# Masks of all later groups counted in group 0 and tested by one branch of TensorE

**Profile.** How to read it: one execution, slowest core, us unless ns; L and a number is a source line. 1 busy time by engine, 2 the same in 40 slices (tenths; PEclk the granted TensorE clock), 3 DMA queues, 4 the chain that set the end, 5 groups by cost and what they waited for, 6 DMA issues and landing times.

```text
span 1209.0 us, 21393 instructions
## 1 busy us (share of the span) xinstructions
PE 887.2 (73%) x7624; PEld 713.5 (59%) x7624; DVE 675.5 (56%) x1378; ACT 419.5 (35%) x594; POOL 373.1 (31%) x288
## 2 busy tenths in 40 slices
PE   5177586897768884788748888488783888769587
PEld 4166365676556763577635766357663676657466
DVE  5166645576455852557526576267653566557462
ACT  3153241542424432334314443144340443434242
POOL 4421321434114340243302443024330443224111
PEclk9699786898988988889879898689997988989889
DMA  7961675815847159362594545754555716756431
GB/s 226 126 115 50 97 98 92 147 36 79 108 105 132 53 81 124 78 116 67 80 110 93 100 83 81 93 104 99 94 82 73 142 60 96 96 117 88 69 82 36
DMA packets 179381, 115.08 MB, mean 95 GB/s; under 512 B 15440, under 2 KB 175952, under 8 KB 179280
## 3 DMA queue, kind: packets, MB, share of 16 engines
q1 hardware_dynamic: 178128, 109.38, 54.6%
q0 software_dynamic: 1152, 4.19, 1.2%
HBM read 83.12 MB, written 29.36 MB: 93 GB/s over the span
## 4 chain that ended last, share of the span: by engine, by line
PE 30%; DMA 21%; DVE 19%; issue 15%; SPq 12%; POOL 2%; ACT 2%; DVEq 0%; ACTq 0%; POOLq 0%
DMA qs<-q_scr 11%; SPq L505 7%; PE ps L863 6%; PE ps L1070 5%; PE ps L349 5%; DMA c_raw<-ctxT 5%; DVE mneg L689 5%; PE ps L520 4%; PE ps L850 4%; DMA q_scr<-parts 3%; DVE xn L314 3%; SPq L794 2%; PE ps L625 2%; DVE stats L303 2%; PE ps L609 2%
## 5 line engine op out<-in xcount | busy, mean ns | idle before, releaser
L689 DVE TENSOR_REDUCE mneg<-ps 128x4 f32<-128x512 f32 x256 | 162.8, 685 | 208.3 <-PE ps L520 207.8
L520 PE MATMUL ps<-ks,qs 96*128 96x128 bf16 x1024 | 105.2, 253 | 173.2 <-issue 105.3
L520 PEld LDWEIGHTS ps<-ks,qs 96*128 96x128 bf16 x1024 | 72.3, 113 | 200.5 <-issue 124.5
L765 ACT ACTIVATE prob<-ps 128x1024 f32<-128x1024 f32 x128 | 131.0, 1024 | 96.3 <-PE ps L609 94.4
L1044 POOL TENSOR_TENSOR ew_lo<-ew_raw,ew_hi 128x512 fp32r<-128x512 f32 x64 | 92.0, 1438 | 174.8 <-ACT ew_hi L1039 174.6
L758 ACT ACTIVATE mrow<-ps 32x128 bf16<-32x128 bf16 x64 | 17.0, 266 | 312.1 <-PE ps L589 311.9
L464 POOL TENSOR_TENSOR parts<-pf,parts 128x1024 bf16<-128x1024 f32 x24 | 51.4, 2140 | 237.8 <-DVE parts L446 237.8
L609 PE MATMUL ps<-qs,ks 98*128 98x128 bf16 x1024 | 85.9, 231 | 19.5 <-DMA qs<-mrow 12.8
L625 PE MATMUL ps<-prob,v_sb 128*17 128x128 f32 x2048 | 88.8, 296 | 14.5 <-DVE pvs L703 14.5
L609 PEld LDWEIGHTS ps<-qs,ks 98*128 98x128 bf16 x1024 | 66.8, 104 | 32.4 <-issue 16.4
L899 DVE CAST h_hi<-pf 128x512 fp32r<-128x512 f32 x64 | 44.8, 700 | 61.0 <-ACT pf L886 61.0
(11 more groups left out here) (153 smaller groups left out, 2080.2 us busy)
## 6 DMA issues: line engine op xcount, KB each, us to landing
ks<-k_scr SPq DMA_DIRECT2D x192, 128.0 KB, 7.0
qs<-q_scr SPq DMA_DIRECT2D x192, 128.0 KB, 8.3
ew_raw<-e SPq DMA_DIRECT2D x128, 128.0 KB, 2.8
k_scr<-parts SPq DMA_DIRECT2D x48, 256.0 KB, 2.4
q_scr<-parts SPq DMA_DIRECT2D x48, 256.0 KB, 2.2
c_raw<-ctxT SPq DMA_DIRECT2D x8, 512.0 KB, 10.5
xa<-x SPq DMA_DIRECT2D x8, 512.0 KB, 12.0
out<-xr POOLq DMA_DIRECT2D x7, 512.0 KB, 10.1
```

The source lines that it names most:

```text
L520: mm = pe.matmul(ps[:, n // 4, (n % 4) * P:(n % 4 + 1) * P], qs[0:SR, h, rows], ks[0:SR, h, rows], start=(n % 4 == 0), stop=True, skip_gro ...
L689: dve.tensor_reduce(mneg[:, b % 2, u * UH + 4 * a:u * UH + 4 * (a + 1)], ps[:, a, :].rearrange("p (h k) -> p h k", k=P), AX.X, ALU.max, ne ...
L765: act.activation(prob[:, u, :], ps[:, 2 + 2 * u:4 + 2 * u, :], ACT.Exp).then_inc(s_exp, 1)
```

**Old kernel.**

| what | value |
|---|---|
| median of 3 runs | 1209.47 us (1205.37 to 1215.79) |
| span of the profiled execution | 1209.0 us |
| TensorE matmuls busy | 887.2 us (73%) |
| VectorE busy | 675.5 us (56%) |
| ScalarE busy | 419.5 us (35%) |
| GpSimd busy | 373.1 us (31%) |
| chain that ended last | PE 30%, DMA 21%, DVE 19%, issue 15%, SPq 12% |
| TensorE idle before L520, put down to "issue" | 105.3 us in 8 waits, the longest 17.8 us |

**Computes.**

```python
# x, ctx: (32, 128, 256); mask: (32, 128, 128)
scores = einsum('bhqd,bhkd->bhqk', q * scale, k)         # 16 heads of 16
scores = scores + ((1.0 - mask) * -10000.0)[:, None]     # first attention only
x = x + softmax(scores) @ v
x = x + ffn(layernorm(x))          # 256 -> 1024 -> 256, signs of weights times a mean
x = x + attention_1(layernorm(x), ctx, ctx) @ Wo.T + bo  # no mask
x = x + experts(x)                 # 8 experts, capacity 512 tokens, used in order of tokens
```

**Change tried.** The masks of groups 1 to 7 are loaded in group 0 into the two halves of `acc`, which is free there, and counted on VectorE into seven columns of `mcnts`: two behind attention 0, two ahead of the FFN, three behind it. At the end of group 0 TensorE sums all seven at once, VectorE adds them into one flag, and TensorE reads it once, ahead of group 1. TensorE's program is nested in branches: the first mask's flag, then the later masks' flag, then (in `ending`) the fill count, which is read ahead of the last expert and not behind it. On the unmasked side TensorE runs group 1, the loop over groups 2 to 6 and group 7 with no flag read; the masked sides hold the same groups with masked attention. The counting of a mask in each later group goes, and two waits of TensorE ahead of the output product become fewer (`s_max` where nothing is summed into that bank, `s_att` altogether, since the transposes wait for it one by one). The other engines keep their loops.

```diff
--- before.py
+++ after.py
@@ -108,7 +108,8 @@
         mparts = sb("mparts", [P, 3, GB, P], BF16)
         mdiff = sb("mdiff", [P, GB, P], BF16)
         mcnt = sb("mcnt", [P, 1])
-        mflag = sb("mflag", [1, 1], I32)
+        mcnts = sb("mcnts", [P, NG - 1])
+        mflag = sb("mflag", [1, 2], I32)
         mneg = sb("mneg", [P, 2, NH])
         mpack = sb("mpack", [P, 2, 2 * NH], BF16)
         mrow = sb("mrow", [2 * NH, 2, P], BF16)
...
@@ -538,29 +542,15 @@
                                start=False, stop=True, skip_group_check=True)
             return mm
 
-        def attention_tensor(pe, l, g):
-            v = 2 * g + l
-            if l == 1:
-                attention_products(pe, l, g, False)
-                return
-
-            pe.wait_ge(s_const, CONSTS)
-            if isinstance(g, int) and g == 0:
-                pe.wait_ge(s_mfl0, 1)
-            else:
-                pe.wait_ge(s_mfl, g)
-            flag = pe.value_load(mflag[0:1, 0:1], min_val=0, max_val=P * GT)
-            with pe.If(flag > 0):
-                attention_products(pe, l, g, True)
-                pe.nop()
-            with pe.Else():
-                attention_products(pe, l, g, False)
-                pe.nop()
-
-        def mask_count_tensor(pe, g):
-
-            pe.wait_ge(s_mcnt, g + 1)
+        def first_mask_tensor(pe):
+
+            pe.wait_ge(s_mcnt, 1)
             pe.matmul(ps[0:1, 1, 0:1], mcnt[:], ones[:, 0:1], start=True, stop=True).then_inc(s_mflmm, 1)
+
+        def later_masks_tensor(pe):
+
+            pe.wait_ge(s_ecnt, NG - 1)
+            pe.matmul(ps[0:1, 1, 0:NG - 1], ones[:, 0:1], mcnts[:], start=True, stop=True).then_inc(s_mflmm, 1)
 
         def transposed_out(pe, v, b):
             pe.wait_ge(s_pvc, GB * v + b + 1)
@@ -811,18 +801,41 @@
                 pool.tensor_tensor(xr[:, b], xa[:, b], att[:, b], ALU.add).then_inc(s_x1, 1)
 
 
-        def mask_vector(dve, g):
-            dve.wait_ge(s_mask, 16 * (g + 1))
-
-            dve.wait_ge(s_mflmm, g)
+        def first_mask_vector(dve):
+            dve.wait_ge(s_mask, 16)
             dve.tensor_scalar(mdiff[:], mask_raw[:], 1.0, 0.0, ALU.not_equal, ALU.add,
                               accum_out=mcnt[:]).then_inc(s_mcnt, 1)
 
-        def mask_flag_vector(dve, g):
-            dve.wait_ge(s_mflmm, g + 1)
-
-            first = isinstance(g, int) and g == 0
-            dve.tensor_copy(mflag[:], ps[0:1, 1, 0:1]).then_inc(s_mfl0 if first else s_mfl, 1)
+        def first_flag_vector(dve):
+            dve.wait_ge(s_mflmm, 1)
+            dve.tensor_copy(mflag[0:1, 0:1], ps[0:1, 1, 0:1]).then_inc(s_mfl0, 1)
+
+        def staged_mask(g):
+
+            return acc[:, 2 * (g % 2):2 * (g % 2) + 2, :].rearrange("p a (b k) -> p (a b) k", k=P)
+
+        def stage_mask_sync(sp, g):
+
+            if g <= 2:
+                sp.wait_ge(s_alpha, 1)
+            else:
+                sp.wait_ge(s_ecnt, g - 2)
+            sp.dma_start(staged_mask(g), mask_g[g]).then_inc(s_early[g % 2], 16)
+
+        def later_mask_vector(dve, g):
+            if g == 1:
+                dve.wait_ge(s_mcnt, 1)
+            else:
+                dve.wait_ge(s_ecnt, g - 1)
+            dve.wait_ge(s_early[g % 2], 16 * ((g + 1) // 2))
+            dve.tensor_scalar(mdiff[:], staged_mask(g), 1.0, 0.0, ALU.not_equal, ALU.add,
+                              accum_out=mcnts[:, g - 1:g]).then_inc(s_ecnt, 1)
+
+        def later_flag_vector(dve):
+            dve.wait_ge(s_mflmm, 2)
+            dve.tensor_reduce(mcnt[0:1, 0:1], ps[0:1, 1, 0:NG - 1], AX.X, ALU.add).then_inc(s_esum, 1)
+            dve.wait_ge(s_esum, 1)
+            dve.tensor_copy(mflag[0:1, 1:2], mcnt[0:1, 0:1]).then_inc(s_mfl, 1)
 
         def mask_pool(pool, g):
 
@@ -1297,6 +1310,9 @@
                 stack_load(sp, qs, q_scr[l], Q_PART, s_qs, query_split(l, g), 2 * g + l, halves)
 
             def body(g, last):
+                if not g_is_later(g):
+                    for m in (1, 2):
+                        stage_mask_sync(sp, m)
                 attention_sync(sp, 0, g)
                 store_k(1, g)
                 load_k(1, g)
@@ -1305,11 +1321,17 @@
                     sp.dma_start(c_raw[:], ctx_g[g + 1]).then_inc(s_ctx, 16)
                     sp.wait_ge(s_x1, GB * (g + 1))
                     sp.dma_start(xa[:], x_g[g + 1]).then_inc(s_x, 16)
-                    sp.wait_ge(s_mcnt, g + 1)
+                    if not g_is_later(g):
+                        for m in (3, 4):
+                            stage_mask_sync(sp, m)
+                        sp.wait_ge(s_mcnt, 1)
                     sp.wait_ge(s_mparts, g + 1)
                     sp.dma_start(mask_raw[:], mask_g[g + 1]).then_inc(s_mask, 16)
                 if g_is_later(g):
                     expert_sync(sp, g - 1, range(RING, IC))
+                if not g_is_later(g):
+                    for m in (5, 6, 7):
+                        stage_mask_sync(sp, m)
                 if not last:
                     store_k(0, g + 1)
                 store_q(sp, 1, g)
@@ -1528,7 +1550,7 @@
             part1_vector(dve, 0, 0)
             v_vector(dve, 0, 0, range(2, GB))
             ln_low(dve, 0, xT_hi, xT_lo)
-            mask_vector(dve, 0)
+            first_mask_vector(dve)
 
             dve.wait_ge(s_w1, 32)
             dve.tensor_reduce(alpha1[:, 0:IC // 2],
@@ -1538,10 +1560,13 @@
             dve.wait_ge(s_alpha, 1)
             dve.tensor_scalar(alpha1[:], alpha1[:], 1.0 / D, None, ALU.mult).then_inc(s_alpha, 1)
             part1_vector(dve, 1, 1)
-            mask_flag_vector(dve, 0)
+            first_flag_vector(dve)
 
             def body(g, last, column):
                 attention_vector(dve, 0, g)
+                if not g_is_later(g):
+                    later_mask_vector(dve, 1)
+                    later_mask_vector(dve, 2)
                 ln = ln_index(1, g)
                 if g_routes(g):
                     ln_low(dve, ln_index(3, 0), xm_hi, xm_lo)
@@ -1561,7 +1586,13 @@
                     dve.wait_ge(s_a2mm, 1)
                     dve.tensor_scalar(alpha2[:], ps[:, 5, 0:D], 1.0 / NI, None, ALU.mult).then_inc(s_alpha, 1)
                     dve.wait_ge(s_alpha, 3)
+                if not g_is_later(g):
+                    later_mask_vector(dve, 3)
+                    later_mask_vector(dve, 4)
                 ffn_vector(dve, g)
+                if not g_is_later(g):
+                    for m in (5, 6, 7):
+                        later_mask_vector(dve, m)
                 ln = ln_index(2, g)
                 dve.wait_ge(s_x2, 2 * (g + 1))
                 ln_stats(dve, xr, ln)
@@ -1592,13 +1623,13 @@
                     expert_low(dve, g - 1, 4)
                 query_split_vector(dve, g)
                 if not last:
-                    mask_vector(dve, g + 1)
                     ln_low(dve, ln, xT_hi, xT_lo)
                 if g_is_later(g):
                     expert_low(dve, g - 1, 5)
                 attention_vector(dve, 1, g, column)
                 if not last:
-                    mask_flag_vector(dve, g + 1)
+                    if not g_is_later(g):
+                        later_flag_vector(dve)
                     if g_routes(g):
                         router_count_vector(dve)
                 else:
@@ -1628,7 +1659,7 @@
             key_products(pe, 1, 0, 0, 2)
             key_products(pe, 1, 0, 1, 3)
             pe.wait_ge(s_pev, 2 * KC)
-            mask_count_tensor(pe, 0)
+            first_mask_tensor(pe)
             pe.wait_ge(s_xlo, KC)
             pe.wait_ge(s_ones, 1)
 
@@ -1642,8 +1673,8 @@
                 mm.then_inc(s_a2mm, 1)
                 pe.wait_ge(s_whi, 4)
 
-            def body(g, last):
-                attention_tensor(pe, 0, g)
+            def body(g, last, masked):
+                attention_products(pe, 0, g, masked)
                 pe.wait_ge(s_max, 2 * NU * (2 * g + 1))
                 pe.wait_ge(s_exp, NU * (2 * g + 1))
                 if g_routes(g):
@@ -1699,7 +1730,7 @@
                 if not last:
                     pe.wait_ge(s_pev, KC * (query_split(1, g) + 1))
                     q_tensor(pe, 0, g + 1, ln_index(0, g + 1))
-                attention_tensor(pe, 1, g)
+                attention_products(pe, 1, g, False)
                 if not last:
                     pe.wait_ge(s_exp, NU * (2 * g + 2) - 1)
                     key_products(pe, 1, g + 1, 0, 2)
@@ -1709,30 +1740,68 @@
                 transposed_out(pe, 2 * g + 1, GB - 1)
                 if not last:
                     key_products(pe, 1, g + 1, 1, 3)
-                    pe.wait_ge(s_max, 2 * NU * (2 * g + 2))
                     if g_routes(g):
+                        pe.wait_ge(s_max, 2 * NU * (2 * g + 2))
                         router_count_tensor(pe)
-                    mask_count_tensor(pe, g + 1)
+                    if not g_is_later(g):
+                        pe.wait_ge(s_max, 2 * NU * (2 * g + 2))
+                        later_masks_tensor(pe)
```

(71 more changed lines are left out.)

**Forecast.** TensorE was taken to set the pace where the change acts. Gains of 62 us and added costs of 28 us summed to -34, so 1175 us, 8 times in 10 between 1155 and 1194.

**After the run.** New time over old: 0.974, so faster.

The changed kernel takes 1179.72 us, the median of four runs (1176.27 to 1184.66), against 1211.99 us for the kernel before: a ratio of 0.974, 95% interval 0.970 to 0.978, so 2.6% faster. Medians are over all runs of a kernel; the ratios leave out two disturbed runs, one of 1590.87 us with the unmasked side first and one of 1201.40 us with groups 2 to 6 written out. The profiled executions are 1178.3 us after and 1209.0 us before, 30.7 us apart.

The account below looks back on a forecast made before the run.

Parts of the forecast that it names:

- the jump over the masked side: Ahead of each group's first scores on TensorE; removing it gains 5 us in group 1, 9 in 2, 36 in 3-6, 8 in 7.
- The loop's jump back: Groups 3 to 6: the first part of the idle stretch, 7.1 us from landing to flag read in group 3, stays.
- That nothing else holds TensorE up once the jump over the masked side is gone: Groups 1 to 7, ahead of first scores: the removed idle time counted as gained, with no term for a later wait.
- The jumps at the end: After TensorE's last work: leaving three nested branches at 5 to 8 us each, against one jump before, adds 13 us.
- the earlier read of the fill count: Ahead of the last expert: reading the fill count there adds 1 us.
- The longer group 0: Group 0, VectorE: masks 3 and 4 delay the FFN about 4 us, mask 7 about 8 more; +14 with counts and landing.
- The seven counts taken out of later groups: VectorE's chain in seven groups: the counts leave at 0.68 us each, gaining 4 us.
- The strongest way to slower: The 9 us behind the flag read are late queries, not the jump; nothing gained there, 1234 us; slower by over 1% 0.03.

**Why the prediction came out near, and where its steps failed.**

The forecast was 1175 us, 34 us less than the 1209.47 us measured before; the changed kernel takes 1179.72 us, and its profiled execution is 30.7 us shorter. The total was close partly by luck: a wait for loads that the forecast didn't have cost 20.5 us, while 13.7 us forecast for the end and 4.6 of the 14 us forecast for group 0 did not come, and these misses nearly cancelled. Another 4 us forecast for the counts were not gained. The change gained because TensorE no longer jumps over masked attention in each group.

**The main cause, the jump over the masked side: right.** In the kernel before, TensorE's program held a masked and an unmasked attention for every group, the masked one first, and TensorE jumped over it each time. Its sequencer's record of that branch lasts 7.4 to 11.0 us, in which the engine gets nothing; the branch that falls through in the changed kernel lasts 0.07 us. The idle time ahead of the first scores of groups 1 to 7 fell from 97.3 to 39.6 us, 57.7 us less, where the forecast had 5 + 9 + 36 + 8 = 58 (by group it was 7.0, 10.6, 32.6 and 7.5 us). That this idle time was the jump's is shown by two runs on the kernel before. With the flag still read and only the branch, the masked side and one wait for `s_att` taken out, it took 1171.48 us instead of 1212.5. With these kept and the unmasked side put first, so that the jump comes behind attention 0, it took 1197.47 us: the idle time ahead of the scores went as well, and 39.0 us of idle time stood behind attention 0, with the jump. The Trainium skill says on its page "Runtime: NRT & Kernel Launch", under "Instruction fetch mechanics", that prefetch is sequential and a taken branch out of the fetched window waits for a load of its target. The traces agree in what they show, a long jump and a cheap fall-through, and the count of packets on the profile's instruction queue, 82 in the kernel before and 72 with the branch taken out, fits it.

**The loop's jump back: right.** The forecast split the 16 us of group 3 at the read of the flag into 7 us for the jump back and 9 us for the jump over the masked side. The records bear it out: the jump back lasts 9.9 us there, from 466.2 to 476.1 us, and the loads landed at 469.32. About 9 us of idle time (8.7 to 9.4) stay in groups 3 to 6 of the changed kernel, since TensorE still loops over groups 2 to 6.

**That nothing else holds TensorE up once the jump over the masked side is gone: wrong, by 20.5 us.** The sum counted the idle time as if only the first half of the stacked queries and keys was needed, since the chain showed only the last thing that released TensorE. In groups 1, 2 and 7 the scores that need the second half now start 12.9 to 14.3 us behind the first ones. Before, the scores started late enough to find the second half there. Now TensorE gets through the scores of the first two batches and stops for 6.3, 5.8 and 8.4 us in groups 1, 2 and 7. In groups 3 to 6 the jump back still hides this: with groups 2 to 6 written out, the kernel took 1174.55 us, and group 3 traded 8.9 us of idle time for 8.1 us of waiting for loads.

**The jumps at the end, forecast at 13 us, and 1 us for the earlier read of the fill count: wrong, 0.3 us was lost.** From the last output product to the end it is 27.2 us, before 26.9. The sequencer's records show two jumps there, of 3.3 and 5.2 us, and not three of 5 to 8. The first began at 1168.6 us, 2.3 us before TensorE's last product ended, and the second ended at 1177.2 us, ahead of the landing of the last store at about 1177.9 us, which ends the kernel now. Before, the one jump of 4.3 us came behind the wait for the last addition to `acc` and held the end up for 2.2 us. The mis-sized term was the count and length of exposed jumps. The records of the branch on the fill count (L1765), after; the longer one is the first jump:

```profile
L1765 PEldq COMPARE_BRANCH  x2: 84/1696/3307, 1150.1 to 1168.6; - x2
```

The two jumps may still cost something, as the last store takes longer to land, 2.9 us before and 5.2 us after (the last figure of each row):

```profile
out<-acc SPq DMA_DIRECT2D x1, 512.0 KB, 2.9
```

```profile
out<-acc SPq DMA_DIRECT2D x1, 512.0 KB, 5.2
```

The store took 5.0 to 5.3 us in the three kernels profiled with these nested branches, and 2.9 to 3.2 us in the three without. Whether the jumps beside it slow it stays open.

**The longer group 0, forecast at 14 us for VectorE's waits for masks and its counts: 9.4 us, and about half of it by another path.** The waits and counts are there: VectorE waits 5.39 us for mask 3, 0.17 us for mask 4 and 2.23 us for mask 7, and counts for 5.0 us, about 13 us in all. The three counts behind the feed-forward layer took 4.3 us with the landing of mask 7, where the forecast had about 8. But 4.6 of the 9.4 us were there before VectorE counted anything, at the end of attention 0, where TensorE waited 4.7 us and not 1.4 for a small load that landed while masks 1 and 2 were being loaded. The forecast had put the loads of masks 1 and 2 at nothing. With the masks of groups 3 to 7 neither loaded nor counted, group 0 ended 5.8 us earlier and the kernel took 1169.71 us; the other 3.6 us stayed.

**The seven counts taken out of later groups, forecast at 4 us: not seen.** From the first scores to the last output product, groups 3 to 6 take 519.5 us in all before and 521.0 after, and 519.3 in the run that keeps the counts and has no branch. The counts were not what those groups waited for.

The strongest way to slower, that the 9 us behind the flag's read were a late arrival of loads and not the jump, is refuted by the run that reads and does not test.

**What to carry to other kernels.**

Look for taken branches in the records of an engine's sequencer before looking at what they decide: put the side that runs in the fall-through place, and decide once ahead of the long program. Turning the sides round in every group alone only moved the jump to the end of the side that runs, and 26 us of the 41 us that the branches cost stayed. Before a stretch of idle time is booked as a gain, ask what lands during it: here a second batch of loads 13 us later took back 20.5 us of 57.7. When work is moved early, its own loads must be asked for early too, or the engine that does it waits for them; and ask which other loads they run beside.

**What the runs showed of the hardware.**

A taken branch costs TensorE 3.3 to 11.9 us over all runs, and 0.065 to 0.093 us if it falls through. The Trainium skill's page "Advanced Engine Details and Errata", under "Control Flow Timing", puts a compare-and-branch at about 108 ns; the records that fall through are a little below it, and those of TensorE's jumps far above. Other engines' jumps are cheap. VectorE's jump back of its loop over groups 2 to 6, after (min/median/max in ns):

```profile
L1642 DVEq COMPARE_BRANCH  x5: 50/56/76, 467.7 to 1024.8; - x5
```

Four of these five are taken, and none is above 0.076 us; VectorE has 166 instructions of work in such a group, TensorE 944 products and as many loads of weights. ScalarE, GpSimd and the DMA queue's engine show 0.04 to 0.06 us. That the length of the body is what makes the difference is likely, but no run varied it.

The profile also lists a DMA queue for instructions. Its packets and MB in the kernel before, with the branch taken out, and in the changed kernel with groups 2 to 6 written out:

```profile
q8 instruction: 82, 1.34, 0.6%
```

```profile
q8 instruction: 72, 1.18, 0.5%
```

```profile
q8 instruction: 65, 1.06, 0.5%
```

TensorE's records show 13 far jumps in the first of these, 5 in the second and 2 in the third; the changed kernel has 6 and 75 packets. This fits instructions being loaded anew after a far jump, but the packets aren't in proportion to the jumps: the kernel with the unmasked side first has 13 jumps and 88 packets.

The same jump over the masked side took 7.4 to 11.0 us ahead of the scores and 4.1 to 7.6 us behind attention 0. This was not expected, and no run settles what it depends on.

Idle time also goes with a lower clock, but not by its length alone. In the changed kernel the first eight scores of group 7, behind 1.34 us of waiting, take 0.62 us at a granted clock of 1.00 (2.4 GHz), and behind 8.89 us of idle time in group 3 the same eight take 1.03 us at 0.50 (1.2 GHz). But behind 2.15 us of waiting in group 1 they take 1.02 us at 0.54, and behind 3.17 us in attention 1 of that group 0.62 us at 0.92. The mean granted clock of group 0 fell from 0.84 to 0.78, and its 888 products were busy for 115.0 us instead of 107.7 us. Part of that comes without the new waits: with the branch taken out and no early counts it was 0.82, and 110.3 us.
